# First stage of a state-space, FFN and attention kernel: other PSUM banks for in_proj and q/k, part of q/k's splitting moved into the next pass

### What does this kernel compute?

```
x = x + ssm(layernorm(x))     # in_proj, causal conv of 4 taps, silu, dt and B projections, scan, gate, out_proj
x = x + ffn(layernorm(x))     # blocks of 32 quantised to an fp6 grid, times a quantised 256x256 weight, plus bias
x = x + attn(layernorm(x))    # 16 heads of 16, causal softmax, projection
x = x + ffn(layernorm(x))
# x is (16, 1024, 256) float32: 16 sequences of 1024 tokens
# ssm: xc, z = split(h @ W_in); u = silu(conv(xc)); dt_raw, B_raw = split(u @ W_x)
#      dt = clip(softplus(dt_raw @ W_dt + b_dt), 1e-4, 1); h[t] = h[t-1] * (1 - dt[t]) + (u * (B_raw @ W_Bp))[t]
#      out = ((h + D * u) * silu(z)) @ W_out
```

### What does the change do?

in_proj takes banks 0, 1, 2 in order (before 2, 0, 1). q/k's units take banks 0, 1, 5, 6, 7, 5, 6, 7, and units 5, 6 and 7 run in the next pass, ahead of out_proj's first three units; in_proj runs five units ahead of them (before four). The middle and lowest parts of q/k's chunks 1 and 2 move to the next pass too, with their stores. On VectorE the reads of units 3 and 4 and the lowest part of chunk 0 come behind the last gate. The first half of LayerNorm 1 is applied by VectorE, the other by ScalarE. Two of the four turnings (transposes) of the next sequence come ahead of the last in_proj unit, with their copies, and silu of chunk 3 comes behind these copies.

```diff
--- before.py
+++ after.py
@@ -117,13 +117,14 @@
     return n + (n - 1) // NMI
 
 
-X_BANK = (2, 0, 1)
+X_BANK = (0, 1, 2)
 Y_BANK = (3, 4)
 Z_BANK = (5, 6)
 S_BANK = 7
 DT_BANK = (0, 1)
 BP_BANK = (7, 2)
-QK_BANK = (0, 1, 2, 7, 0, 1, 7, 2)
+QK_BANK = (0, 1, 5, 6, 7, 5, 6, 7)
+QK_LATE = (5, 6, 7)
 E_BANK = (0, 1, 2)
 M_BANK = (3, 4, 5)
 W_BANK = 6
@@ -132,7 +133,7 @@
 STEPS = {
     "x_ahead_loaded": 16, "x_loaded": 16, "x_mid_stored": 16, "v_stored": 16,
     "stats0": NT, "stats1": NT, "stats2": NT, "small1": SMALL, "small2": SMALL,
-    "applied0": NT, "applied1": NT, "applied2": NT,
+    "applied0": NT, "applied1": TPH, "applied1_late": TPH, "applied2": NT,
     "turned0": NU, "turned1": NU, "turned2": NU,
     "feature_major0": NU, "feature_major1": NU, "feature_major2": NU,
     "in_proj": 4 * NC, "in_proj_read": 4 * NC, "conv": NC * (TAPS - 1), "u_ready": NC,
@@ -238,7 +239,7 @@
                 step(nc.vector.scalar_tensor_tensor(mean, mean, -0.5, y, ALU.mult, ALU.mult), wait=False)
             assert k[0] == SMALL
 
-        def quantise(dve, s, name, applied, xn, x_q, qs, half, parts=range(4)):
+        def quantise(dve, s, name, applied, n_applied, xn, x_q, qs, half, parts=range(4)):
 
             tiles = slice(half * TPH, (half + 1) * TPH)
             cols = slice(half * TPH * NB, (half + 1) * TPH * NB)
@@ -248,7 +249,7 @@
             wide = [P, TPH * NB, BLK]
             k = half * QZ
             if 0 in parts:
-                dve.wait_ge(sem[applied], at(applied, s, (half + 1) * TPH))
+                dve.wait_ge(sem[applied], at(applied, s, n_applied))
                 nc.vector.tensor_reduce(sc, v, axis=AX.X, op=ALU.max, apply_absolute_value=True).then_inc(sem[name], 1)
             if 1 in parts:
                 dve.wait_ge(sem[name], at(name, s, k + 1))
@@ -447,7 +448,8 @@
 
                     def body(s, late=True, back=True, front=True, ahead=True):
                         if late:
-                            parts(s - 2, 3)
+                            for n in range(1, 4):
+                                parts(s - 2, n)
                         if back:
                             store_mid(s - 1)
                             if front:
@@ -455,8 +457,7 @@
                         if ahead:
                             load_ahead(s + 2)
                         if back:
-                            for n in range(3):
-                                parts(s - 1, n)
+                            parts(s - 1, 0)
                             store_v(s - 1)
 
                     load_ahead(0)
@@ -469,7 +470,8 @@
                     body(n_seq - 2, ahead=False)
                     body(n_seq - 1, ahead=False)
                     body(n_seq, front=False, ahead=False)
-                    parts(n_seq - 1, 3)
+                    for n in range(1, 4):
+                        parts(n_seq - 1, n)
                     sp.wait_ge(sem["x_mid_stored"], at("x_mid_stored", n_seq, 0))
                     sp.wait_ge(sem["v_stored"], at("v_stored", n_seq, 0))
                     for n in range(4):
@@ -508,13 +510,13 @@
                             pe.wait_ge(sem["feature_major0"], at("feature_major0", s, NU))
                         if u < 3:
                             pe.wait_ge(sem["in_proj_read"], at("in_proj_read", s, 0))
-                            pe.wait_ge(sem["qk_rest"], at("qk_rest", s - 2, (3, 5, 6)[u]))
-                            name = ("ub_ready", "dt_exp", "dt_exp")[u]
-                            pe.wait_ge(sem[name], at(name, s, 0))
+                            if u < 2:
+                                pe.wait_ge(sem["qk_rest"], at("qk_rest", s - 2, u + 1))
+                                pe.wait_ge(sem["dt_exp"], at("dt_exp", s, 0))
+                            else:
+                                pe.wait_ge(sem["ub_ready"], at("ub_ready", s, 0))
                         else:
                             pe.wait_ge(sem["in_proj_read"], at("in_proj_read", s, u - 2))
-                        if u == 6:
-                            pe.wait_ge(sem["qk_rest"], at("qk_rest", s - 2, 8))
                         c, half = divmod(u, 2)
                         project(X_BANK[u % 3], w_in_sb[:, :, c * P:(c + 1) * P], xt0, half
                                 ).then_inc(sem["in_proj"], 1)
@@ -533,7 +535,7 @@
                         if u >= 2:
                             pe.wait_ge(sem["feature_major1"], at("feature_major1", s, u - 1))
                         else:
-                            pe.wait_ge(sem["feature_major2"], at("feature_major2", s - 1, u + 3))
+                            pe.wait_ge(sem["qk_rest"], at("qk_rest", s - 1, u + 6))
                         turn(u, xn).then_inc(sem["turned1"], 1)
 
                     def ffn1(s, u):
@@ -546,7 +548,7 @@
 
                     def state_in(s):
                         pe.wait_ge(sem["u_ready"], at("u_ready", s, NC))
-                        pe.wait_ge(sem["ub_ready"], at("ub_ready", s, 0))
+                        pe.wait_ge(sem["qk_rest"], at("qk_rest", s - 1, 0))
                         for c in range(NC):
                             for half in range(2):
                                 last = nc.tensor.matmul(ps[64 * half:64 * half + 64, S_BANK, :], w_x_sb[:, c, :],
@@ -559,7 +561,7 @@
                         if v == 0:
                             pe.wait_ge(sem["state_ready"], at("state_ready", s, 1))
                         if v < 2:
-                            pe.wait_ge(sem["in_proj_read"], at("in_proj_read", s, (14, 16)[v]))
+                            pe.wait_ge(sem["in_proj_read"], at("in_proj_read", s, (16, 15)[v]))
                         else:
                             pe.wait_ge(sem["dt_exp"], at("dt_exp", s, v - 1))
                             pe.wait_ge(sem["ub_ready"], at("ub_ready", s, v - 1))
@@ -581,16 +583,15 @@
                     def qk(s, u, front):
 
                         n, half = divmod(u, 2)
-                        pe.wait_ge(sem["feature_major2"], at("feature_major2", s, 2 * half + 2))
-                        if u >= 4:
-                            pe.wait_ge(sem["qk_rest"], at("qk_rest", s, (1, 2, 4, 3)[u - 4]))
-                            if u == 7 and front:
-                                pe.wait_ge(sem["in_proj_read"], at("in_proj_read", s + 2, 4))
+                        pe.wait_ge(sem["feature_major2"], at("feature_major2", s, (2, 4, 3, 4, 2, 4, 2, 4)[u]))
+                        if u in QK_LATE:
+                            pe.wait_ge(sem["qk_rest"], at("qk_rest", s, u - 2))
                         else:
                             pe.wait_ge(sem["qk_rest"], at("qk_rest", s, 0))
-                            if front:
-                                name = ("dt_exp", "dt_exp", "ub_ready", "ub_ready")[u]
-                                pe.wait_ge(sem[name], at(name, s + 1, (7, 8, 8, 7)[u]))
+                            if front and u < 2:
+                                pe.wait_ge(sem["dt_exp"], at("dt_exp", s + 1, u + 7))
+                            if front and u == 4:
+                                pe.wait_ge(sem["ub_ready"], at("ub_ready", s + 1, 7))
                         col = (n % 2) * D + (n // 2) * P
                         project(QK_BANK[u], w_attn_sb[:, :, col:col + P], xt, half
                                 ).then_inc(sem["qk_proj"], 1)
@@ -613,15 +614,15 @@
 
                     def body(s, late=True, back=True, front=True, ahead=True):
                         if front:
-                            for u in range(4):
+                            for u in range(5):
                                 in_proj(s, u)
                         for u in range(NU):
-                            if late and u < 2:
-                                qk(s - 2, 6 + u, front)
+                            if late and u < len(QK_LATE):
+                                qk(s - 2, QK_LATE[u], front)
                             if back:
                                 out_proj(s - 1, u)
                         if front:
-                            for u in range(4, 12):
+                            for u in range(5, 12):
                                 in_proj(s, u)
                         for half in range(2):
                             if back:
@@ -632,13 +633,16 @@
                             if back:
                                 ffn1(s - 1, 2 * half)
                                 ffn1(s - 1, 2 * half + 1)
+                            if half == 1 and ahead:
+                                turn0(s + 1, 0)
+                                turn0(s + 1, 1)
                             if front:
                                 in_proj(s, 13 + 2 * half)
                         if front:
                             state_in(s)
                         if ahead:
-                            for u in range(NU):
-                                turn0(s + 1, u)
+                            turn0(s + 1, 2)
```

(82 more changed lines are left out.)

### What does the profiler show before the change?

How to read it: one execution, slowest core, us unless ns; L and a number is a source line. 1 busy time by engine, 2 the same in 40 slices (tenths; PEclk the granted TensorE clock), 3 DMA queues, 4 the chain that set the end, 5 groups by cost and what they waited for, 6 DMA issues and landing times.

```text
span 3985.0 us, 72324 instructions
## 1 busy us (share of the span) xinstructions
PE 3610.9 (91%) x21960; PEld 1944.1 (49%) x21960; DVE 3210.9 (81%) x5881; ACT 2413.3 (61%) x4290; POOL 340.7 (9%) x523
## 2 busy tenths in 40 slices
PE   5888888888888888579999999999999999999997
PEld 2455555555555554334454454455455454545544
DVE  4888888888888878588888788888888887888884
ACT  4566666666666665237666566666666665666663
POOL 0000000000000000001111111111111111111110
PEclk9999999999999999779999999999999999999998
DMA  2122222222222211354434344433343343233411
GB/s 76 35 75 75 76 75 74 74 74 74 74 74 74 74 64 72 104 81 76 61 67 79 61 71 71 82 65 66 66 70 71 72 82 71 50 76 70 71 28 43
DMA packets 160076, 278.86 MB, mean 70 GB/s; under 512 B 26912, under 2 KB 77280, under 8 KB 151584
## 3 DMA queue, kind: packets, MB, share of 16 engines
q1 hardware_dynamic: 159776, 275.02, 30.2%
HBM read 172.18 MB, written 101.71 MB: 69 GB/s over the span
## 4 chain that ended last, share of the span: by engine, by line
PE 45%; DVE 8%; issue 3%; ACT 1%; DVEq 0%; DMA 0%; ACTq 0%; SPq 0%
PE ps L1163 12%; PE ps L1124 11%; PE ps L1146 11%; DVE m_part L1417 4%; PE ps L1207 3%; PE ps L1189 3%; PE ps L1128 2%; PE ps L1172 1%; ACT prob L1328 1%; PE ps L198 1%; DVE xn_c L266 1%; DVE xq_c L261 1%; PE ps L1180 0%; PE ps L1198 0%; DVE k_stack L1508 0%
## 5 line engine op out<-in xcount | busy, mean ns | idle before, releaser
L1328 ACT ACTIVATE prob<-ps 128x512 f32<-128x512 f32 (+1 forms) x2432 | 1269.7, 579 | 747.9 <-PE ps L1146 614.1
L1417 DVE TENSOR_REDUCE m_part<-ps 128x1 f32<-128x512 f32 (+3 forms) x2432 | 1449.1, 655 | 288.1 <-PE ps L1124 142.1
L1124 PE MATMUL ps<-k_stack,q_stack 96*128 96x512 bf16 (+3 forms) x3072 | 858.2, 334 | 83.2 <-DVE ps L1511 43.8
L1146 PE MATMUL ps<-q_stack,k_stack 128*128 128x512 bf16 (+3 forms) x3072 | 824.1, 329 | 26.2 <-issue 19.4
L1401 POOL TENSOR_SCALAR_AFFINE_SELECT prob<-prob 128x512 f32<-128x512 f32 x512 | 333.8, 664 | 3577.5 <-ACT prob L1328 3577.5
L482 PE MATMUL ps<-xt,w_in_sb 128*128 128x512 f32 x1024 | 494.1, 629 | 116.3 <-DVE rest L943 85.5
L1163 PE MATMUL ps<-prob,v_sb 128*17 128x512 f32 (+3 forms) x6144 | 586.0, 500 | 0.0
L1124 PEld LDWEIGHTS ps<-k_stack,q_stack 96*128 96x128 bf16 x3072 | 290.2, 98 | 406.5 <-DVE m_part L1417 226.8
L1146 PEld LDWEIGHTS ps<-q_stack,k_stack 128*128 128x128 bf16 x3072 | 269.9, 98 | 277.1 <-ACT prob L1328 85.3
L1128 PE MATMUL ps<-mask_qk,ident_h 128*128 128x128 bf16 x2048 | 396.8, 222 | 0.0
L482 PEld LDWEIGHTS ps<-xt,w_in_sb 128*128 128x128 f32 x1024 | 197.2, 201 | 364.4 <-issue 239.3
(11 more groups left out here) (138 smaller groups left out, 4187.0 us busy)
## 6 DMA issues: line engine op xcount, KB each, us to landing
parts_dram<-part SPq DMA_DIRECT2D x192, 256.0 KB, 2.0
q_stack<-parts_dram SPq DMA_DIRECT2D x384, 128.0 KB, 4.3
k_stack<-parts_dram SPq DMA_DIRECT2D x384, 128.0 KB, 6.5
v_dram<-v_aug SPq DMA_DIRECT2D x16, 1088.0 KB, 4.6
v_sb<-v_dram SPq DMA_DIRECT2D x16, 1088.0 KB, 5.8
x_ahead<-in_L_attn_a_x SPq DMA_DIRECT2D x16, 1024.0 KB, 5.2
x_res<-in_L_attn_a_x SPq DMA_DIRECT2D x16, 1024.0 KB, 7.5
mid_dram<-x_mid SPq DMA_DIRECT2D x16, 1024.0 KB, 5.0
```

What stands on the lines that cost most here:

```text
L1124: last = nc.tensor.matmul(out_cols, q_stack[0:STACK, h, qt * P:(qt + 1) * P], k_stack[0:STACK, h, seg * BANK:seg * BANK + w], start=True, ...
L1146: last = nc.tensor.matmul(ps[:, E_BANK[x % 3], m * w:(m + 1) * w], k_stack[:, h, kb * P:(kb + 1) * P], q_stack[:, h, q0:q0 + w], start=Tru ...
L1328: nc.scalar.activation(prob[:, y % PROBS, j * PACK[i]:(j + 1) * PACK[i], 0:w], ps[:, E_BANK[x % 3], 0:PACK[i] * w].rearrange("p (h q) -> p ...
L1417: nc.vector.tensor_reduce(m_part[:, seg, j:j + heads, qt], src, axis=AX.X, op=ALU.max, negate=True).then_inc(sem["max_read"], 1)
```

### What were the times without the change?

| what | value |
|---|---|
| time, median of 3 runs | 3979.84 us (3979.66 to 3982.51) |
| the profiled execution | 3986.67 us, span 3985.0 us |
| one pass of the loop (starts of in_proj's second unit, 804.82 and 903.69) | 98.87 us |
| stretch 100 to 1600 us: TensorE, VectorE, ScalarE busy | 1326.49, 1233.16, 904.54 us |
| granted TensorE clock in that stretch | 0.97 |
| whole span: TensorE, VectorE, ScalarE busy | 91%, 81%, 61% |

### Faster or slower?

Change in run time: -3.3%.

The kernel after takes 3849.8 us (median of 4 runs, 3845.16 to 3853.31) against 3981.18 us before in the same comparison: a ratio of 0.9669, 95% interval 0.9652 to 0.9686. The profiled execution took 3853.31 us, its span is 3851.6 us at a granted clock of 0.973.

The account below looks back on a forecast made before the run. The prediction took TensorE as the first stage's busiest engine, held up mainly at the head. 6.45 us there plus 1 to 2 in the middle made about 8 a pass, 118 over 15 passes, less 3: 3865 us, range 3835 to 3905.

Parts of the forecast that it names:

- the wait at the head of the pass: Before in_proj's first two units, TensorE's idle 1.42 and 5.03 us for VectorE's q/k reads would go with the new banks.
- the last gate would end some 3 us earlier: On VectorE, reads and a difference (1.38 and 1.22 us) leave the stretch ahead of the gate, ending it when TensorE asks.
- 6.45 us a pass forecast: Head of the pass: about 6.45 us of TensorE waiting before in_proj's first two units gained nearly whole.
- 1 to 2 us a pass forecast: Middle of the pass: net gain from fewer units before the first turning, the half LayerNorm and moved turnings, despite later VectorE.
- TensorE's wait of 1.39 us for ScalarE's reads of in_proj: Middle of the pass: ScalarE's reads were expected still to hold in_proj as before, for 1.39 us.
- The turnings that moved up: Middle of the pass: they were to fill waits around the state projection; no separate size given.
- VectorE would run some 1.5 us later there: Middle: four more applications (about 1.3 us) and q/k reads and differences between the residual adds delay VectorE 1.5 us.
- 8 forecast: Whole pass of the first stage: head's 6.45 us plus the middle's 1 to 2 us, about 8 us gained.
- 15 passes: First stage: the gain of about 8 us a pass was counted over 15 passes, making 118 us.
- the 3 us set against the gain for a longer end of the stage: End of the first stage: a longer tail was to cost some 3 us, subtracted from the 118 us.
- The feared way to a slower kernel: VectorE delivers residual sums and LayerNorm late, the middle loses 7 us a pass; about 3990 us, chance of slower 0.04.

### Why was the prediction right in direction and size, and which terms were off?

The time fell from 3981.2 to 3849.8 us, by 131; forecast was 3865 us, and the range of 3835 to 3905 held it.

**The main cause.** It is the wait at the head of the pass. Before, the first two in_proj units were to go into banks that still held q/k units which VectorE, busy with the scan, had not read, and TensorE idled 1.42 and 5.03 us in each pass until it had. With other banks, later q/k units and three VectorE operations put behind the last gate, the five in_proj units run in one piece. With the changes to the LayerNorm and the turnings undone the kernel took 3853.9 us against 3983.6 in its comparison: 130 us, as much as the whole change within the intervals. In that run the stretch from the first q/k unit to the first output projection fell from 34.54 to 26.08 us, which over fourteen passes is some 118 of the 130 us. It also kept ScalarE's new order in the middle (its copies of LayerNorm 1's turnings ahead of a read and a silu), and the part of the pass behind the first turning was 1.36 us shorter; no run took the two apart. The prediction named this wait and expected it to be gained nearly whole; that step held, and so did the one that the last gate would end some 3 us earlier and just when TensorE asks for it: counted from the first q/k unit it was done 25.33 us into the pass instead of 28.84, 3.5 us earlier, at 746.73 us in the trace after, and the first output projection began at 747.19.

**The head was mis-sized: 6.45 us a pass forecast, 8.75 measured.** The sum took the two waits for the whole loss and read past what follows them. TensorE's granted clock was 0.50, the 1.2 GHz level, for 3.61 us behind the wait of 5.03 us, and a matmul record took 0.86 us there instead of 0.43. That this cost real time a run showed directly: with 4.3 us of useless matmuls put into the wait, the old kernel's pass got 1.70 us shorter and its time fell by 19 us, to 3964.0, at a clock of 1.00 throughout. So the wait cost its own 6.45 us plus about 1.7, and the remainder of 0.6 is in restarts and small gaps that no run took apart. The Trainium skill, page "TensorE: Matmul & The Clock Gate", section "HAM oscillation — how this bites in real kernels", takes the extra time as the throttled time multiplied by (1 − 1.2/2.4); with the 3.61 us of this trace that is an estimate of 1.8 us, and the measured 1.70 agrees.

**The middle was mis-sized the other way: 1 to 2 us a pass forecast, 0.24 measured.** TensorE's wait of 1.39 us for ScalarE's reads of in_proj, which was expected to stay, did go, and the part up to the first turning got 1.45 us shorter. But the part behind it got 1.21 us longer, with new waits of 0.78 and 1.72 us for VectorE. The turnings that moved up were to fill waits around the state projection; a wait of 1.25 us there is gone, but from the state's first output matmul to the next q/k unit TensorE took 9.52 us before and 9.54 after. The prediction had said that VectorE would run some 1.5 us later there, and still booked a net gain. What failed is that it added the middle's gain to the head's as if each stood alone. They overlap: the half LayerNorm, the turnings and ScalarE's new order by themselves brought 49 us (3934.3 against 3983.6), of which some 19 are probably ScalarE's new order, and the half LayerNorm and the turnings on top of everything else only 4 (3849.8 against 3853.9), which the intervals don't tell from nothing. Between the last gate and the end of the second LayerNorm VectorE had idled 10.9 us a pass before; it idled 2.1 us with the LayerNorm and the turnings undone and 1.2 us with the whole change. It had become the limit: with 2.1 us a pass of its convolution left out, the new kernel's pass fell from 89.88 to 87.92 us and its time to 3823.5.

**Misses that partly cancelled.** Per pass +2.3 us at the head and about -1.3 in the middle, from 8 forecast to 8.99; that the sum came within some 15 us of the result is in part luck. The sum counted 15 passes, where 14 carry the full wait and make 126 of the 134 us. And the 3 us set against the gain for a longer end of the stage did not show: from the last sequence's first turning of LayerNorm 1 to the second stage's first matmul it took 84.59 us instead of 86.81. The feared way to a slower kernel, VectorE so late that the middle loses 7 us a pass, has the right engine and the wrong size: the part behind the first turning lost 1.21.

**What the half LayerNorm is worth.** Nothing that can be measured in this kernel: with it back on ScalarE the time was 3849.6 us. TensorE then waits 0.28 and 1.85 us for ScalarE's reads instead of 0.78 and 1.72 us for VectorE. VectorE spends 1.38 us on the half LayerNorm and saves a wait of 0.99 us for ScalarE.

### What carries over to other kernels?

Price a TensorE wait by the wait and by what runs behind it: look at the granted clock of the few microseconds after it, here 0.50 for 3.61 us, which made a wait of 6.45 us a pass worth more than 8. When a change removes a wait of the busiest engine, add up the idle time that is left on the second-busiest engine between the same two marks. Work that the change moves there takes its share of that idle time first (4.6 of 10.9 us here), and the gains have to share the rest. So gains measured one at a time (130 and 49 us here) can't be summed; together they came to 131. Look first whether the two runs have a part of the change in common, as they had here: that part is counted twice.

### What did the runs show of the hardware?

Useless work can shorten a pass: 4.3 us of matmuls inside a wait of 5.03 us made it 1.70 us shorter. Twice as many, 8.6 us, overshot the wait by 3.6 us and still lengthened the pass by only 1.58. An fp32 matmul with 512 columns shows as two records of 0.43 us each, which has to be counted when work is sized from a trace.
